# A graph network's edge loop: rows selected on TensorE, three steps per loop against three and four in turn

## The diff under test

In odd loops the last row of all four chunks comes from TensorE, in even loops that of three, as before. The one-hots of an odd loop have 512 columns, those of an even one 384; `edges`, which holds them, grows by a third. The histogram operands have two slots in place of four, the histograms are taken after tiles 6, 20, 31 and 41 of a pass and not after tiles 0 to 3, one loop later in number than before, and three of loop 0 stand beside the A products. The rows of the loop before are turned after tile 3 and not after tile 14.

```diff
+HISTOGRAMS = [6, 20, 31, 41]
-ON_PE = 3
+ON_PE = [3, 4]
-        edges = sb("edges", [P, 14 * 3 * P // 2])
+        edges = sb("edges", [P, 14 * 4 * P // 2])
-        oh_lo = sb("oh_lo", [P, SLOTS, TWOS, P, 2], BF16)
-        oh_hi = sb("oh_hi", [P, SLOTS, TWOS, NT, 2], BF16)
+        oh_lo = sb("oh_lo", [P, 2, TWOS, P, 2], BF16)
+        oh_hi = sb("oh_hi", [P, 2, TWOS, NT, 2], BF16)
-        EPICK = ON_PE * P
+        EDGES = [n * P for n in ON_PE]
+        EPICK = max(EDGES)
# GpSimd
-                for j in range(CHUNK if i < FIRST or s < SLOTS - ON_PE else CHUNK - 1):
+                for j in range(CHUNK if i < FIRST or s < SLOTS - ON_PE[i % 2] else CHUNK - 1):
# ScalarE
-                    ins = act.activation(oh_act[r][:, k, :], names[q], ACT.Abs, bias=node_neg[:, t:t + 1])
+                    ins = act.activation(oh_act[r][:, k, 0:EDGES[q]], names[q], ACT.Abs, bias=node_neg[:, t:t + 1])
# TensorE
+            histogram(0, 0)
+            histogram(0, 1)
             for g in range(NG):
                 for h in range(2):
                     product(g, h, pM[:, 2 + h], w0T[:, D:2 * D], a_ready, a_taken)
+            histogram(0, 2)
...
-                        mm = pe.matmul(pGT[q], B_parts[part][:, t, :], hot,
+                        mm = pe.matmul(pGT[q], B_parts[part][:, t, :], hot[:, 0:EDGES[q]],
...
-                    if t < SLOTS:
-                        histogram(i - FIRST, t)
-                    if t == 2 * PERIOD and since(i, FIRST + 1):
+                    if t in HISTOGRAMS:
+                        at = HISTOGRAMS.index(t)
+                        histogram(i - 1 if at else i - 2, (at - 1) % SLOTS)
+                    if t == BY_ACT - 1 and since(i, FIRST + 1):
                         turn_picked(i - 1, 1 - q)
...
# VectorE
-                dve.tensor_scalar(oh_dve_at(q * (used + 1) + m), keys[q], node_key[:, t:t + 1],
+                dve.tensor_scalar(oh_dve_at(q * (used + 1) + m)[:, 0:EDGES[q]], keys[q][:, 0:EDGES[q]], node_key[:, t:t + 1],
...
-                if j == 0 and later(i):
-                    dve.wait_ge(counted, i * SLOTS + s - (SLOTS - 1))
+                if j == 0 and (later(i) or s > 1):
+                    dve.wait_ge(counted, i * SLOTS + s - 1)
...
-                on_pe = since(i, FIRST) and s >= SLOTS - ON_PE
+                on_pe = since(i, FIRST) and s >= SLOTS - ON_PE[q]
...
-                        rows = pG[q][:, (s - 1) * P:s * P]
+                        m = s - (SLOTS - ON_PE[q])
+                        rows = pG[q][:, m * P:(m + 1) * P]
```

More of the change, by code:

```diff
@@ L197, in gnn_block @@
         assert NT == PERIOD * (NT // PERIOD) and (NT // PERIOD) * BY_DVE == DVE_SPLIT[-1][1]
-        names_more = sb("names_more", [P, EPICK])
-        names = [names_more[:], w0_both[:, 0:EPICK]]
+        names_more = sb("names_more", [P, EDGES[0]])
+        names = [names_more[:], w0_both[:, 0:EDGES[1]]]
         keys_sb = fix[:, 0:EPICK // 2]
@@ L220, in gnn_block @@
         high_of = high_words.bitcast(BF16).rearrange("p (a n k) -> p a n k", a=1, k=2)
-        pGT = [pM[:, q, 0:EPICK] for q in range(2)]
-        pG = [pM[:, 2 + q, 0:EPICK] for q in range(2)]
+        pGT = [pM[:, q, 0:EDGES[q]] for q in range(2)]
+        pG = [pM[:, 2 + q, 0:EDGES[q]] for q in range(2)]
         x_in = [sem(f"x_in{g}") for g in range(NG)]
@@ L344, in pe_loops, with gathers_before @@
             yield LOOPS - 1, 1
-        def gathers_before(i, s):
+        def gathers_before(i, s, q):
             if isinstance(i, int) and i < FIRST:
                 return (i * SLOTS + s) * CHUNK
-            return (i - FIRST) * (SLOTS * CHUNK - ON_PE) + FIRST * SLOTS * CHUNK + s * CHUNK - max(s - 1, 0)
+            turns = (i - q - FIRST) // 2 if isinstance(i, int) else i // 2 - FIRST // 2
+            whole = SLOTS * CHUNK
+            return (turns * (2 * whole - sum(ON_PE)) + FIRST * whole + q * (whole - ON_PE[0])
+                    + s * CHUNK - max(s - (SLOTS - ON_PE[q]), 0))
         def since(i, first):
@@ L430, in of_loop @@
             def of_loop(table, i):
-                return table[(i + 1) * SLOTS - ON_PE:(i + 1) * SLOTS, :].rearrange(
-                    "(a r) e -> a (r e)", a=1).to_broadcast([P, EPICK])
+                q = i % 2
+                return table[(i + 1) * SLOTS - ON_PE[q]:(i + 1) * SLOTS, :].rearrange(
+                    "(a r) e -> a (r e)", a=1).to_broadcast([P, EDGES[q]])
             def load_names(i):
@@ L446, in load_keys @@
                     sp.wait_ge(keys_taken, i - FIRST)
-                sp.dma_start(keys_sb.bitcast(BF16), of_loop(pe_keys, i)).then_inc(keys_in, 16)
+                sp.dma_start(keys_sb[:, 0:EDGES[i % 2] // 2].bitcast(BF16), of_loop(pe_keys, i)).then_inc(keys_in, 16)
             def store_rows(i, s):
@@ L634, in take_picked @@
                 act.wait_ge(picked[q], turn_of(i, q))
-                act.activation(gT, pGT[q], ACT.Copy).then_inc(gT_ready, 1)
+                act.activation(gT[:, 0:EDGES[q]], pGT[q], ACT.Copy).then_inc(gT_ready, 1)
             def one_hots(i, q, p):
@@ L644, in one_hots @@
                     t = p * PERIOD + k
-                    ins = act.activation(oh_act[r][:, k, :], names[q], ACT.Abs, bias=node_neg[:, t:t + 1])
+                    ins = act.activation(oh_act[r][:, k, 0:EDGES[q]], names[q], ACT.Abs, bias=node_neg[:, t:t + 1])
                 ins.then_inc(oh_far, 1)
                 act.wait_ge(oh_far, n + 1)
-                act.activation(oh_act[r], oh_act[r], ACT.Relu, bias=ones[:, 0:1], scale=-1.0
+                act.activation(oh_act[r][:, :, 0:EDGES[q]], oh_act[r][:, :, 0:EDGES[q]], ACT.Relu, bias=ones[:, 0:1], scale=-1.0
                                ).then_inc(oh_act_ready, 1)
@@ L776, in _, with histogram @@
             pe.matmul(pO[:, 256:257], w1[:, 2, :], u_col[:], start=True, stop=True).then_inc(u_ready, 1)
+            def histogram(i, s):
+                pe.wait_ge(onehots, i * (SLOTS * 3) + s * 3 + 3)
+                for j in range(CHUNK):
+                    mm = pe.matmul(pH[:, 0:NT], oh_lo[:, s % 2, j // 2, :, j % 2], oh_hi[:, s % 2, j // 2, :, j % 2], start=False, stop=False,
+                                   skip_group_check=True)
+                mm.then_inc(counted, 1)
+            histogram(0, 0)
+            histogram(0, 1)
             for g in range(NG):
@@ L794, in turn_picked @@
                     pe.wait_ge(max_done[SLOTS - 1], i - 1)
-                for m in range(ON_PE):
+                for m in range(ON_PE[q]):
                     mm = pe.transpose(pG[q][:, m * P:(m + 1) * P], gT[:, m * P:(m + 1) * P], ident[:])
@@ L825, in _ @@
                         mm.then_inc(oh_dve_used, 1)
-                    if t < SLOTS:
-                        histogram(i - FIRST, t)
-                    if t == 2 * PERIOD and since(i, FIRST + 1):
+                    if t in HISTOGRAMS:
+                        at = HISTOGRAMS.index(t)
+                        histogram(i - 1 if at else i - 2, (at - 1) % SLOTS)
+                    if t == BY_ACT - 1 and since(i, FIRST + 1):
                         turn_picked(i - 1, 1 - q)
             turn_picked(LOOPS - 1, 1)
-            for i in range(LOOPS - FIRST, LOOPS):
-                for s in range(SLOTS):
-                    histogram(i, s)
+            histogram(LOOPS - 2, SLOTS - 1)
+            for s in range(SLOTS):
+                histogram(LOOPS - 1, s)
             pe.matmul(pH[:, 0:NT], zeros_b[:], zeros_b[:, 0:NT], start=False, stop=True,
@@ L929, in _ @@
             dve.wait_ge(const_set, 6)
-            dve.tensor_copy(oh_lo[:, SLOTS - 1, 0], iota_i[:].rearrange("p (n a) -> p n a", a=1).to_broadcast(
+            dve.tensor_copy(oh_lo[:, 1, 0], iota_i[:].rearrange("p (n a) -> p n a", a=1).to_broadcast(
                 [P, P, 2])).then_inc(dve_own, 1)
-            dve.tensor_copy(oh_hi[:, SLOTS - 1, 0], iota_i[:, 0:NT].rearrange("p (n a) -> p n a", a=1).to_broadcast(
+            dve.tensor_copy(oh_hi[:, 1, 0], iota_i[:, 0:NT].rearrange("p (n a) -> p n a", a=1).to_broadcast(
                 [P, NT, 2])).then_inc(dve_own, 1)
@@ L1070, in low_bits @@
                 dve.tensor_tensor(
-                    oh_lo[:, s, h * (n // 2):(h + 1) * (n // 2)], low_of.to_broadcast([P, n // 2, P, 2]),
+                    oh_lo[:, s % 2, h * (n // 2):(h + 1) * (n // 2)], low_of.to_broadcast([P, n // 2, P, 2]),
                     lo_b[:, bass.ds(k0, n)].rearrange("p (a c k) -> p a c k", c=1, k=2).to_broadcast([P, n // 2, P, 2]),
@@ L1077, in high_bits @@
                 dve.tensor_tensor(
-                    oh_hi[:, s], high_of.to_broadcast([P, TWOS, NT, 2]),
+                    oh_hi[:, s % 2], high_of.to_broadcast([P, TWOS, NT, 2]),
                     hi_b[:, bass.ds(k0, CHUNK)].rearrange("p (a c k) -> p a c k", c=1, k=2).to_broadcast(
@@ L1098, in beside @@
                         dve.wait_ge(keys_in, (i - FIRST + 2) * 16)
-                        dve.tensor_copy(key_words[1 - q], keys_sb).then_inc(keys_taken, 1)
```

(15 more changed lines are left out.)

## What the kernel has to compute

```python
h = maximum(layernorm(x), 0)
feat = concat([h[dst], h[src] - h[dst]]); msg = feat @ W.T + b
x = x + relu(segment_max(msg, dst))
h = maximum(layernorm(x), 0)
agg = segment_sum(edge_attr, dst)
x = x + relu(relu(concat([h, agg, u]) @ W1 + b1) @ W2 + b2) @ W3 + b3
```

## Where the time went without the edit

| | |
|---|---|
| time, median of 3 runs (range) | 1102.35 us (1101.25 to 1103.86) |
| the profiled execution's own time, its span | 1101.9 us, 1100.2 us |
| busy: PE, DVE, ACT, POOL | 787.5, 867.9, 717.4, 801.8 us |
| chain that ended last, by engine | POOL 70%, issue 22%, PE 4% |
| mean granted TensorE clock | 0.918 of full speed |
| mean DMA rate | 217 GB/s |

### Profiler output for the unedited kernel

One profiled execution on the slowest core, in us unless ns is written; L12 is line 12 of the kernel. 1 busy time (PEld: TensorE's weight loads), 2 busy tenths in 40 slices (PEclk: granted clock), 3 DMA queues, 4 the chain that ended last, 5 costly groups with the idle time before them and its releaser, 6 DMA issues.

```text
span 1100.2 us, 20720 instructions
## 1 busy us (share of the span) xinstructions
PE 787.5 (72%) x4990; PEld 447.0 (41%) x4990; DVE 867.9 (79%) x2874; ACT 717.4 (65%) x1082; POOL 801.8 (73%) x835
## 2 busy tenths in 40 slices
PE   6236777777876887777777878778777778741597
PEld 6224334443443444334433434344434444421355
DVE  7696788888787887887878878878788778886675
ACT  4258677768676776776768667776677668710475
POOL 5587777777777777777777777777777777774772
PEclk9658999999999899999999899999999999985699
DMA  8765777788788878887887778878877887784353
GB/s 219 200 191 172 217 235 221 238 237 235 217 239 238 232 222 229 241 235 215 240 241 228 222 222 249 235 219 231 245 228 219 225 247 231 219 251 153 100 152 100
DMA packets 87036, 239.09 MB, mean 217 GB/s; under 512 B 20083, under 2 KB 46171, under 8 KB 73756
## 3 DMA queue, kind: packets, MB, share of 16 engines
q1 hardware_dynamic: 60028, 181.51, 53.6%
q0 software_dynamic: 26768, 56.54, 21.3%
q10 hardware_dynamic: 144, 0.13, 0.1%
HBM read 122.44 MB, written 115.68 MB: 216 GB/s over the span
## 4 chain that ended last, share of the span: by engine, by line
POOL 70%; issue 22%; PE 4%; DMA 1%; DVE 1%; ACT 0%; POOLq 0%; DVEq 0%; ACTq 0%
POOL ring L537 67%; POOL ring L567 3%; PE pM L758 1%; PE pT L749 1%; PE pO L900 0%; DMA X<-x_dram 0%; PE pM L878 0%; PE pH L888 0%; PE pM L879 0%; DMA ring<-run_rows,end_i 0%; DMA B_rows<-AB 0%; DMA ring<-B_rows,src_t 0%; DVE stats L948 0%; DMA run_rows<-fix,fix_i 0%; POOLq L534 0%
## 5 line engine op out<-in xcount | busy, mean ns | idle before, releaser
L537 POOL DMA_INDIRECT ring<-B_rows,src_t x760 | 737.5, 970 | 240.8 <-issue 231.3
L818 PE MATMUL pM<-edges,AB 128*128 128x384 bf16 x2352 | 600.7, 339 | 0.0
L818 PE MATMUL pM<-edges,tiles 128*128 128x384 bf16 x1176 | 401.3, 341 | 209.4 <-DVE edges L1060 203.6
L818 PEld LDWEIGHTS pM<-edges,AB 128*128 128x128 bf16 x2352 | 237.5, 101 | 143.3 <-issue 23.2
L1144 DVE SCALAR_TENSOR_TENSOR ring<-ring,keep 128x128 f32<-128x128 f32 x832 | 287.8, 346 | 0.0
L1132 DVE SCALAR_TENSOR_TENSOR ring<-ring,drop 128x128 f32<-128x128 f32 x760 | 261.0, 343 | 10.5 <-DMA ring<-B_rows,src_t 5.6
L648 ACT ACTIVATE edges<-edges,ones 128x1536 bf16<-128x1536 bf16 x168 | 264.6, 1575 | 5.5
L818 PEld LDWEIGHTS pM<-edges,tiles 128*128 128x128 bf16 x1176 | 118.0, 100 | 363.9 <-DVE edges L1060 297.2
L1060 DVE TENSOR_SCALAR edges<-pT,tiles 128x384 bf16<-128x384 bf16 x504 | 209.2, 415 | 60.7 <-DMA ring<-B_rows,src_t 28.4
L645 ACT ACTIVATE edges<-names_more,tiles 128x384 bf16<-128x384 f32 x336 | 178.7, 603 | 68.9 <-PE pM L818 54.9
L645 ACT ACTIVATE edges<-w_both,tiles 128x384 bf16<-128x384 f32 x336 | 178.6, 602 | 67.5 <-PE pM L818 67.3
(11 more groups left out here) (148 smaller groups left out, 377.9 us busy)
## 6 DMA issues: line engine op xcount, KB each, us to landing
run_rows<-ring SPq DMA_DIRECT2D x103, 1024.0 KB, 5.1
ring<-edge_attr_dram SPq DMA_DIRECT2D x104, 448.0 KB
ring<-B_rows,src_t POOLq DMA_INDIRECT x760, 4.0
ring<-edge_attr_dram SPq DMA_DIRECT2D x104, 60.0 KB
X<-x_dram SPq DMA_DIRECT2D x6, 448.0 KB, 6.6
B_rows<-AB SPq DMA_DIRECT2D x6, 448.0 KB, 3.0
names_more<-pe_names SPq DMA_DIRECT2D x12, 192.0 KB
fix<-pe_keys SPq DMA_DIRECT2D x24, 96.0 KB
```

Of the source, the lines that this page charges most:

```text
L537: pool.indirect_dma_start(gat[:, s, j, :], None, B_rows, bass.IndirectOffsetOnAxis(ap=src_t[:, k0 + j:k0 + j + 1], axis=0), engine_sem=gat ...
L818: mm = pe.matmul(pGT[q], B_parts[part][:, t, :], hot, start=(t == 0 and part == 0), stop=(t == NT - 1 and part == 2))
```

## Expected

The prediction took GpSimd's issue of gathers to bound the edge loop. Taking off 12 gathers at 1.27 us, 15.2 us, with the added work fitting on other engines, it forecast 1,087.3 us, between 1,084 and 1,096 us.

## Measured

Change in run time: -1.4%.

| | before | after |
|---|---|---|
| time, median | 1102.14 us | 1085.52 us |
| range of the runs | 1101.25 to 1103.86 us | 1085.06 to 1086.59 us |
| profiled execution's span | 1100.2 us | 1083.9 us |
| gathers of the edge loop | 760 | 748 |
| mean granted TensorE clock | 0.918 | 0.937 |

The ratio is 0.9855, with an interval of 0.9843 to 0.9868, which is 16.0 us less. By the medians alone it is 16.6 us less (0.9849, inside the interval). The prediction took off 15.2 us.

What follows compares the result with a forecast made beforehand.

Steps and rivals of the forecast that it cites:

- the gathers alone: Edge loop on GpSimd: 12 of 760 gathers go, 12 x 1.27 us = 15.2 us, all on the path setting the end.
- the rest of the change: Stages ahead of and behind the gathers keep their work; added work lies on other engines and fits into 36.8 us.
- a pass of 512 columns: TensorE, odd loop's picks: 0.65 us per tile, 32 us for 49 tiles, with histograms and turns 34 us, beside 36.8 us.
- a third more: ScalarE, four Abs and one Relu in odd loops' picks: 5.3 us per period, some 34 us for seven with overlap.
- VectorE's one-hots were expected to grow: VectorE, odd loops: 21 one-hots of 415 ns grow by about 0.14 us each, 3 us.
- The other side: TensorE and ScalarE need 40 us for an odd loop's rows, GpSimd waits: about 1,108 us; chance of slower 0.08.
- most of a ring of 32 steps ahead: Edge loop: GpSimd's lead, by which it should not feel VectorE's waits for TensorE; no time given.
- TensorE at the lower clock: Odd loops' picks: TensorE and ScalarE partly at the lower clock, within the loss case of 40 us per odd loop.
- The histograms' waits: Two histogram slots make VectorE wait for TensorE more often, which GpSimd should not feel; no size given.

## Afterwards

### Why the prediction was right, and the terms that it mis-sized

**The main cause.** The kernel became faster because GpSimd issues 748 gathers and not 760. It is the bound of the edge loop: it issues a gather every 1.27 us (about 0.97 us of work and 0.30 us of issue), and between 200 and 900 us it never stands still for more than those 0.3 us, before the change or after it. Twelve gathers are 12 x 1.27 = 15.3 us. With everything of the change in place and only the twelve gathers issued again, the kernel took 1101.31 us against 1101.35 us for the kernel before: no gain. With only the twelve gathers left out and nothing picked in their place, it took 1084.81 us. The change takes 1085.52 us. By the ratios to the kernel before, twelve gathers are worth (0.9998 - 0.9855) x 1101.35 = 15.7 us with the wide picks in place, and (0.9984 - 0.9849) x 1101.35 = 14.9 us without them.

**The predicted time** was 1,087.3 us, the measured one 1,085.5. The prediction put the gain at the gathers alone, 12 x 1.27 = 15.2 us; that term holds. Its own sum, 1102.35 - 15.2, gives 1,087.15 us, not 1,087.3. It took the rest of the change as worth nothing, and for the parts this isn't so: with three picked rows in every loop and only the histograms and turns rearranged, the kernel took 1099.69 us, 1.7 us less than before, a term that the sum lacked. With the wide picks added to that and still 760 gathers it took 1101.31 us. By the medians the two parts cancel, and together they are the nothing that was predicted, which is luck as far as the sum goes: the prediction had named neither. In the profiled executions these differences stand in the gathers themselves, 970 ns on the mean before, 966 rearranged, 968 with the wide picks; through what, the runs don't tell. The change gained 0.8 us more than 15.2 by its ratio and 1.4 more by the medians. The interval is 1.4 us wide to either side, and no run assigns this remainder to a cause.

**What is hidden.** The prediction said that a pass of 512 columns has to fit beside the 29 gathers of an even loop, 36.8 us, and that TensorE needs 34 us for it, at 0.65 us per tile. The timeline of the change shows two tiles' first products in a wide pass, 0.65 us apart:

```profile
508.50 0.38 PE L827 MATMUL pM<-edges,tiles 128*128 128x512 bf16 x1
...
509.15 0.38 PE L827 MATMUL pM<-edges,tiles 128*128 128x512 bf16 x1
```

The whole pass, from its first product to the first of the narrow pass behind it, took 37.8 us:

```profile
492.67 0.38 PE L827 MATMUL pM<-edges,tiles 128*128 128x512 bf16 x1
...
497.69 0.39 PE L827 MATMUL pM<-edges,tiles 128*128 128x512 bf16 x1 [2.59 <-DVE edges L1070]
...
499.46 0.40 PE L827 MATMUL pM<-edges,tiles 128*128 128x512 bf16 x1 [0.95 <-DVE edges L1070]
...
530.50 0.33 PE L827 MATMUL pM<-edges,tiles 128*128 128x384 bf16 x1
```

Without its two waits for VectorE's one-hots (2.59 and 0.95 us) it is 34.3 us, so the 34 us of work were right. But with them the pass was 1 us longer than the 36.8 us, and the time didn't suffer. The condition was stricter than the kernel: a wide and a narrow pass share the 57 gathers of two loops, 72.2 us.

ScalarE was put at a third more for all its work. Its timeline, two periods of a wide pass:

```profile
505.47 2.56 ACT L651 ACTIVATE edges<-w_both,tiles 128x512 bf16<-128x512 f32 x4 [3.80 <-PE pM L827]
508.06 2.00 ACT L654 ACTIVATE edges<-edges,ones 128x2048 bf16<-128x2048 bf16 x1
510.00 2.56 ACT L651 ACTIVATE edges<-w_both,tiles 128x512 bf16<-128x512 f32 x4
```

This period takes 4.53 us, 32 us for seven, where 34 us were expected; the four Abs take 2.56 us against 2.12 at 384 columns, a fifth more and not a third, so part of an instruction's time doesn't grow with its columns. VectorE's one-hots were expected to grow by 0.14 us each; by shape they take 481 ns at 512 columns and 416 at 384, so 0.07 us each, half of it. Both errors lay on engines off the path, and cost the forecast nothing. Had one of these engines been the bound, the mistaken scaling could have decided the case.

**The other side.** The strongest way to a loss was that TensorE and ScalarE, coupled by two buffers, would be late with an odd loop's rows, so that VectorE waits at the first chunk's last row and GpSimd for its buffers. The timeline shows how far off that was. TensorE turns the four picked rows, and VectorE reads the first of them:

```profile
532.45 0.60 PE L805 MATMUL pM<-ident,b_f 128*128 128x128 f32 x4
```

```profile
537.95 0.34 DVE L1146 SCALAR_TENSOR_TENSOR ring<-ring,drop,pM 128x128 f32<-128x128 f32 x1
```

They were ready about 5 us before they were read. Behind VectorE there is a second margin. The prediction said that GpSimd runs most of a ring of 32 steps ahead; by the timelines it is only 8 to 11 gathers beyond the one that VectorE takes, before the change and after it. What protects GpSimd is the rest of the ring, slots that VectorE has long freed. The chunk whose last row VectorE takes at 537.95 us is filled anew from here on, 16.4 us after VectorE is done with it:

```profile
554.66 0.94 POOL L543 DMA_INDIRECT ring<-B_rows,src_t  x1 [0.30 <-issue]
```

Over loops 4 to 23 this margin was never under 15.6 us, and never under 14.3 us with four rows picked in every loop. With four rows picked in every loop, where each pass is a wide one, the kernel took 1069.27 us, 32.1 us less than before for 24 gathers fewer (24 x 1.27 is 30.5), and GpSimd still waited for nobody: the only idle time of its gathers there was the 0.3 us of issue.

**TensorE at the lower clock.** The prediction feared stretches at the lower level. The mean granted clock was 0.918 of full speed before, 0.937 after, and 0.950 with four rows in every loop; from 400 to 600 us it was 0.97, 0.97 and 0.99. TensorE's idle time in front of its products fell alongside, from 162.2 to 99.9 to 36.4 us between 200 and 900 us. More work per pass came with less time at the lower level, not with more. That the idle time sets the clock isn't shown: with the twelve gathers left out and three rows picked in every loop TensorE waited 147.7 us, less than before the change, and its mean clock was 0.908.

**The histograms' waits.** The prediction expected VectorE to wait for TensorE more often with two slots. The profile shows the reverse, 34.2 us in 18 waits at the first one-hots of a chunk before and 0.6 us in 2 after. The row of before, 200 to 900 us:

```profile
DVE oh_lo L1070 <- PE pH L786: 34.2, 18, 3.4
```

But 29.2 us in 19 waits now stand at the same instruction as issue: the same standstill under another name. It lies off the path either way, as the gathers' pace shows.

### What to carry to other kernels

Where one engine issues without a gap, count its instructions: the gain is the number taken away times its pace from start to start (1.27 us here, not the 0.97 us of the busy column), as long as the engines that take over the work keep idle time. Read how much they have left from their waits in the steady stretch (162, 100 and 36 us in 700 us for three, three and four, and four picked rows). Read the margin of the issuing engine as the time from a buffer's release to its next use (15.6 us here), and not as its lead over the consumer. Scale the instructions of the other engines by the difference of two measured shapes rather than by the ratio of columns. To learn whether a trade of work between engines paid by what it took or by what it rearranged, put back the taken part alone, and leave it out alone.

### What the runs showed of the hardware that was not expected

VectorE stands still for over 3 us once in every second loop, at the first one-hot of the first chunk. Its timeline of after:

```profile
495.72 0.42 DVE L1080 TENSOR_TENSOR oh_lo<-pT,lo_b 128x512 bf16<-128x512 bf16 x1 [3.21 <-issue]
...
567.96 0.42 DVE L1080 TENSOR_TENSOR oh_lo<-pT,lo_b 128x512 bf16<-128x512 bf16 x1 [3.28 <-issue]
```

The two are 72.2 us apart, the 57 gathers of two loops, and a pass of VectorE's loop body holds two loops: the standstill comes where the body begins anew. At the same instruction of the odd loop, the second in the body, it is 0.28 us:

```profile
529.87 0.42 DVE L1080 TENSOR_TENSOR oh_lo<-pT,lo_b 128x512 bf16<-128x512 bf16 x1 [0.28 <-issue]
```

Before the change one of 3.20 us stood at the same place and was put down to the histogram products, though the last of these ended 0.7 us before it was over, and the one that VectorE needed 2.8 us before:

```profile
500.23 0.37 PE L786 MATMUL pH<-oh_hi,oh_lo 128*128 128x49 bf16 x8
...
502.33 0.37 PE L786 MATMUL pH<-oh_hi,oh_lo 128*128 128x49 bf16 x8
...
503.43 0.42 DVE L1070 TENSOR_TENSOR oh_lo<-pT,lo_b 128x512 bf16<-128x512 bf16 x1 [3.20 <-PE pH L786]
```

After the change the same one is called issue. A releaser that the profile infers can be only the last event known to it. The Trainium skill ("Runtime: NRT & Kernel Launch", section Instruction fetch mechanics) says that a taken branch whose target isn't in the fetched window makes the sequencer fetch it before it goes on. The place of this gap agrees with that; no run here changed the length of the body, so it isn't shown to be the cause. The gap costs nothing here, since VectorE catches up at 0.85 to 0.92 us in most steps while GpSimd issues one gather in 1.27.
